# Per-image order of the layer norms in the token stages of a two-layer scan and attention kernel

**Profiler page.** The page is one execution under the profiler, slowest core; times in us unless marked ns, Lnnn a source line. Parts: engine busy times, 40 slices in busy tenths (PEclk is TensorE's granted clock), DMA queues, the critical chain, the costliest instruction groups (busy, mean ns, idle before and its releaser), DMA issues.

```text
span 11237.5 us, 132464 instructions
## 1 busy us (share of the span) xinstructions
PE 8103.7 (72%) x25660; PEld 4277.1 (38%) x25660; DVE 9079.6 (81%) x7926; ACT 4890.9 (44%) x8334; POOL 8584.2 (76%) x4788
## 2 busy tenths in 40 slices
PE   5777777766677777776667777777666777777766
PEld 2333333344333333334433333333443333333344
DVE  6899999954689999995478999999547899998954
ACT  2444444442344444444234444444423444444442
POOL 3999999931399999993149999999313999999921
PEclk9899989986789989898678998899867899899986
DMA  3666666630266656653026655665302666666620
GB/s 93 181 185 184 186 188 186 184 82 5 81 184 185 183 178 189 187 182 78 6 86 182 187 181 174 190 186 182 79 5 84 184 187 183 187 189 181 185 59 9
DMA packets 701605, 1637.38 MB, mean 146 GB/s; under 512 B 188807, under 2 KB 204488, under 8 KB 700308
## 3 DMA queue, kind: packets, MB, share of 16 engines
q1 hardware_dynamic: 654068, 1594.44, 47.2%
q10 hardware_dynamic: 47104, 38.55, 1.2%
HBM read 1590.90 MB, written 41.75 MB: 145 GB/s over the span
## 4 chain that ended last, share of the span: by engine, by line
POOL 30%; issue 26%; PE 21%; DVE 13%; DMA 5%; SPq 2%; ACT 1%; POOLq 1%; DVEq 1%; ACTq 0%
POOL arena L491 14%; POOL arena L500 7%; PE ps L1195 6%; DMA arena<-bc_scratch 4%; DVE arena L887 4%; PE ps L1291 4%; DVE arena L898 3%; PE ps L1168 3%; POOL arena L484 2%; POOL arena L481 2%; SPq L390 2%; DVE xconv L872 2%; PE ps L1320 2%; POOL arena L479 2%; POOL arena L471 2%
## 5 line engine op out<-in xcount | busy, mean ns | idle before, releaser
L887 DVE TENSOR_TENSOR_SCAN arena<-ps,carry,arena 128x784 f32<-128x784 f32 x3072 | 5604.3, 1840 | 303.8 <-POOL arena L491 264.2
L491 POOL TENSOR_TENSOR arena<-arena 128x784 f32<-128x784 f32 x3072 | 5635.4, 1864 | 115.3 <-DMA arena<-bc_scratch 113.1
L1195 PE MATMUL ps<-arena,ident 128*128 128x392 f32 x12288 | 4997.0, 544 | 0.0
L637 ACT ACTIVATE ps<-arena,negA 128x784 f32<-128x784 f32 x3072 | 2814.3, 916 | 4154.1 <-DVE arena L887 3927.8
L1195 PEld LDWEIGHTS ps<-arena,ident 128*128 128x128 f32 x12288 | 2565.0, 213 | 1540.6 <-issue 511.2
L1187 PE MATMUL ps<-arena,sel 96*128 (+1 forms) x4608 | 1280.1, 363 | 2008.1 <-DVE arena L898 1729.3
L898 DVE TENSOR_TENSOR arena<-arena,ps 128x784 f32<-128x784 f32 x2304 | 2184.3, 948 | 389.2 <-PE ps L1187 388.3
L457 POOL TENSOR_TENSOR arena<-arena,neg_half 112x4 f32<-112x4 f32 (+1 forms) x176 | 204.9, 1180 | 1890.1 <-DVE arena L1001 1705.8
L1187 PEld LDWEIGHTS ps<-arena,sel 96*128 96x128 bf16 x4608 | 357.8, 101 | 3256.9 <-DVE arena L898 2554.2
L500 POOL TENSOR_TENSOR arena<-arena 128x784 f32<-128x784 f32 x768 | 1430.4, 1862 | 106.9 <-PE ps L1195 105.5
L479 POOL TENSOR_TENSOR arena<-arena 128x784 f32<-128x784 f32 x192 | 357.2, 1861 | 519.4 <-ACT arena L593 519.4
(11 more groups left out here) (141 smaller groups left out, 6262.4 us busy)
## 6 DMA issues: line engine op xcount, KB each, us to landing
arena<-bc_scratch SPq DMA_DIRECT2D x2560, 392.0 KB
arena<-bc_scratch SPq DMA_DIRECT2D x2560, 196.0 KB
bc_scratch<-arena ACTq DMA_DIRECT2D x64, 196.0 KB, 3.7
xconv<-in_x SPq DMA_DIRECT2D x8, 1176.0 KB, 13.3
xn_scratch<-arena SPq DMA_DIRECT2D x4, 2352.0 KB, 10.6
c_scratch<-arena ACTq DMA_DIRECT2D x64, 147.0 KB, 3.9
arena<-c_scratch ACTq DMA_DIRECT2D x64, 147.0 KB, 3.1
arena<-xn_scratch SPq DMA_DIRECT2D x4, 2352.0 KB, 13.4
```

The source lines that it names most:

```text
L491: pool.tensor_tensor(hb[:, (t * N + i) % HSLOTS, :], u[:, t, :], b_sb[:, j, :], ALU.mult).then_inc(dbx_ready, 1)
L637: act.activation(dA[i % 2], dt[:, t, :], ACT.Exp, scale=negA[:, k * UPS + t * N + i:k * UPS + t * N + i + 1]).then_inc(dA_ready, 1)
L887: dve.tensor_tensor_scan(here, dA[i % 2], here, carry[:, t * N + i:t * N + i + 1], ALU.mult, ALU.add).then_inc(h_ready, 1)
L1195: mm = pe.matmul(ps[:, y_bank + h, 0:RCH], ident[:], buf[:, h * RCH:(h + 1) * RCH], start=False, stop=False, skip_group_check=True)
```

**Old kernel.**

| | before |
|---|---|
| time, median of 3 runs | 11213.32 us (11207.93 to 11217.64) |
| the profiled execution | 11239.32 us, span 11237.5 us |
| VectorE (DVE) busy | 9079.6 us, 81% |
| GpSimd (POOL) busy | 8584.2 us, 76% |
| TensorE (PE) busy | 8103.7 us, 72% |
| ScalarE (ACT) busy | 4890.9 us, 44% |
| granted TensorE clock, mean | 0.857 of full speed |

**Computes.**

```python
def _L0_conv_ref(x, ...):
    x = x + ss2d(layer_norm(x, ln1_w, ln1_b), in_proj_w, conv_w, ...)
    h = layer_norm(x, ln2_w, ln2_b)
    h = jax.nn.gelu(h @ fc1_w.T + fc1_b) @ fc2_w.T + fc2_b
    return x + h

def _L1_attn_ref(x, Wqkv, bqkv, Wff, bff):
    ...
    attn = jnp.einsum('bhnd,bhmd->bhnm', q, k) * D ** (-0.5)
    y = jnp.einsum('bhnm,bhmd->bhnd', attn, v)
    y = y.transpose(0, 2, 1, 3).reshape(B, N, E)
    return y @ Wff + bff

def _ln_t(v, eps=1e-5):
    m = jnp.mean(v, axis=-1, keepdims=True)
    s = jnp.var(v, axis=-1, keepdims=True)
    return (v - m) / jnp.sqrt(s + eps)

    x = _L0_conv_ref(x, ...)
    t = _to_tokens(x)
    t = t + _L1_attn_ref(_ln_t(t), L1_attn_Wqkv, ...)
    t = t + _L1_ffn_ref(_ln_t(t), L1_ffn_W1, ...)
```

**Change tried.** The norm's helper now takes a function that does the residual add of one image and returns the step count that its successors wait for. For image 0 VectorE does the add, sum, mean, centring, square, sum and variance; then for image 1 the add up to the centring; then it scales image 0; then it does image 1's square, sum and variance; then it scales image 1. This holds for the three norms of the token stages. In TensorE's program of the MLP step the two loops over the images, transposes and fc1, are made one: transpose and fc1 of image 0, then transpose and fc1 of image 1. The programs of ScalarE and GpSimd are as before, and every operation keeps its size.

```diff
--- before.py
+++ after.py
@@ -966,7 +966,7 @@
                         dve.tensor_tensor(yscan[:, :, cols[i]], yscan[:, :, cols[i]], sq_c[i],
                                           ALU.mult).then_inc(norm_scaled, 1)
 
-                def ln_tokens(steps, done, src, ready, n, gram=None):
+                def ln_tokens(steps, src, ready, n, before, gram=None):
 
 
 
@@ -978,30 +978,37 @@
 
                     body = cen[:, :, 0:C]
                     mean, var = stat[:, 0, :], stat[:, 1, :]
-                    for s in range(2):
-                        dve.wait_ge(steps, done + (s - 1))
+
+                    def centre(s):
+                        done = before(s)
+                        dve.wait_ge(steps, done)
                         apart(dve)
                         dve.tensor_reduce(four(mean, s), src(s), AX_X, ALU.add).then_inc(steps, 1)
-                    for s in range(2):
-                        dve.wait_ge(steps, done + (s + 1))
+                        dve.wait_ge(steps, done + 1)
                         dve.tensor_scalar(four(mean, s), four(mean, s), 1.0 / C, None, ALU.mult).then_inc(steps, 1)
-                    if gram is not None:
-                        dve.wait_ge(gram_added, gram + 1)
-                    for s in range(2):
-                        dve.wait_ge(steps, done + (s + 3))
+                        if gram is not None:
+                            dve.wait_ge(gram_added, gram + 1)
+                        dve.wait_ge(steps, done + 2)
                         dve.tensor_tensor(four(body, s), src(s), wide_stat(0, s), ALU.subtract).then_inc(steps, 1)
-                    for s in range(2):
-                        dve.wait_ge(steps, done + (s + 5))
+                        return done + 3
+
+                    def variance(s, done):
+                        dve.wait_ge(steps, done)
                         dve.tensor_tensor(four(sqt, s), four(body, s), four(body, s), ALU.mult).then_inc(steps, 1)
-                    for s in range(2):
-                        dve.wait_ge(steps, done + (s + 7))
+                        dve.wait_ge(steps, done + 1)
                         dve.tensor_reduce(four(var, s), four(sqt, s), AX_X, ALU.add).then_inc(steps, 1)
-                    for s in range(2):
-                        dve.wait_ge(steps, done + (s + 9))
+                        dve.wait_ge(steps, done + 2)
                         dve.tensor_scalar(four(var, s), four(var, s), 1.0 / C, 1e-5, ALU.mult, ALU.add).then_inc(ln_var, 1)
-                    for s in range(2):
+
+                    def scale(s):
                         dve.wait_ge(ln_rstd, n * 2 + (s + 1))
                         dve.tensor_tensor(four(body, s), four(body, s), wide_stat(2, s), ALU.mult).then_inc(ready, 1)
+
+                    variance(0, centre(0))
+                    done = centre(1)
+                    scale(0)
+                    variance(1, done)
+                    scale(1)
 
 
                 dve.memset(xT[C:C + 1, :, :], 1.0).then_inc(ones_set, 1)
@@ -1022,18 +1029,21 @@
                     def res(s):
                         return xt[:, s, ds(q * 4, 4), :]
 
-                    for s in range(2):
+                    def project(s):
                         dve.wait_ge(outproj_ready, it * 2 + (s + 1))
                         dve.tensor_tensor(res(s), res(s), tokens(3 + s), ALU.add).then_inc(ln_step, 1)
-                    ln_tokens(ln_step, done + 2, res, ln2_ready, p * 3 * NCH + q * 2, it * 2)
-                    for s in range(2):
+                        return done + 6 * s + 1
+
+                    def mixed(s):
                         dve.wait_ge(fc2_ready, it * 2 + (s + 1))
                         dve.tensor_tensor(res(s), res(s), tokens((6, 3)[s]), ALU.add).then_inc(ln_step, 1)
-                    for s in range(2):
-                        dve.wait_ge(ln_step, done + (s + 13))
+                        dve.wait_ge(ln_step, done + 12 + 7 * s + 1)
                         dve.tensor_tensor(res(s), res(s), b_f2[:].unsqueeze(1).to_broadcast([TOK, 4, C]),
                                           ALU.add).then_inc(ln_step, 1)
-                    ln_tokens(ln_step, done + 16, res, tok_ready, p * 3 * NCH + q * 2 + 1)
+                        return done + 12 + 7 * s + 2
+
+                    ln_tokens(ln_step, res, ln2_ready, p * 3 * NCH + q * 2, project, it * 2)
+                    ln_tokens(ln_step, res, tok_ready, p * 3 * NCH + q * 2 + 1, mixed)
                     if more:
                         gated_dve(q + 1)
 
@@ -1066,10 +1076,12 @@
                     def res(s):
                         return xt[:, s, ds(q * 4, 4), :]
 
-                    for s in range(2):
+                    def attended(s):
                         dve.wait_ge(att_out, it * 2 + (s + 3))
                         dve.tensor_tensor(res(s), res(s), tokens(6 + s), ALU.add).then_inc(att_step, 1)
-                    ln_tokens(att_step, it * ATT_STEPS + 2, res, ffn_ready, p * 3 * NCH + 2 * NCH + q)
+                        return it * ATT_STEPS + 6 * s + 1
+
+                    ln_tokens(att_step, res, ffn_ready, p * 3 * NCH + 2 * NCH + q, attended)
 
                 def hidden_dve(q):
                     it = p * NCH + q
```

**Predicted.** Nothing is saturated in the token stages; a chain of handoffs bounds them. About 2 us x 28 = 56 us from MLP steps, zero from attention, less some for the clock, gives 41 us: 11172 us, range 11110 to 11250.

**Effect.** Run time stayed within half a per cent, down by 0.22%.

| | before | after |
|---|---|---|
| time, median of 15 runs each | 11224.76 us (11207.93 to 11252.69) | 11199.29 us (11172.22 to 11231.23) |
| ratio, 95% interval | | 0.9978 (0.9968 to 0.9989) |
| span of the profiled execution | 11237.5 us | 11196.2 us |
| MLP loops of the four pairs, from the memset ahead of the loop to the Gram copy behind it | 261.3, 261.3, 261.4, 261.4 us | 255.4, 248.4, 251.9, 255.3 us |
| attention loop, from the Gram copy to the last result | 126.8 us | 127.6 us |

The change made the kernel 25 us faster, with 12 to 36 us inside the interval. In the two traces the MLP loops gave 34.4 us over four pairs and the attention loops took 3.2 us back.

A forecast was written before the change was run, and what follows sets the result against it.

The forecast's parts named there:

- Image 0 is ready about 2 us earlier in the first norm: Norm ahead of fc1: image 0's scale 5.2 us after its add, 2.1 us earlier; image 1's scale stays where it is.
- The split of fc1 returns that, net +0.4 us: Between the fc1 halves: a transpose and the wait for ScalarE's affine, about 1.7 us, shared before; net +0.4 us.
- The second norm gives 1.6 us a step: Norm behind fc2: image 0's scale 2.7 us earlier, image 1's 0.7; output projection starts about 1.6 us earlier.
- The clock costs some 15 of 56 us: MLP loop: a split fc1 could raise TensorE's clock later and eat half the gain; 56 us nominal became 41 us.
- The strongest way to the other side: Pause inside fc1 keeps TensorE at 1.2 GHz through fc2 and z projection; 3 us per MLP step, about 11300 us; slower 0.17.
- Staying high over the shorter pause could add, to 90 us in all: Ahead of the second transposes: a shorter idle stretch could keep TensorE's high clock, raising the gain to about 90 us.
- The attention loop: zero, within 3 us: Attention loop: both images must be scaled first; dependent single-image chain as long as the alternating pair: zero, within 3 us.

**Why the prediction was right in direction and wrong in size.**

The prediction was 11172 us, 41 us below the time then known before (11213.32 us, 3 runs). Measured was 11199.29 us against 11224.76 us in the same set of runs: 25 us less, inside the stated range, but only three fifths of the forecast gain, and less than half of the distance from the later time before to 11172 us. Of that distance 11 us come from the time before alone, which was that much lower in its first three runs.

The change acts in an MLP loop of seven steps and an attention loop of seven steps, each run four times. The 41 us were 56 us from the MLP loops, less 15 us for TensorE's clock, and nothing from the attention loops. In the traces the miss is the sum of three terms: the 56 us were 51.8 us where the clock cost nothing more (4.2 us less), the clock took 17.4 us in the first profile (2.4 us more), and the attention loops took 3.2 us more instead of nothing. That leaves 31.2 us; when the same kernel was profiled again the clock took 10.7 us and 37.9 us were left. The kernel's medians moved by 25 us (12 to 36 us) on the first occasion and by 36 us on the second; the 6 us that separate the first from its trace lie within the interval and were not resolved. The step of the prediction that failed is thus the gain of a step, summed to 2.0 us and measured at 1.7 us, and beside it the zero for the attention loop.

The main cause of what was measured: in the second norm of an MLP step, the one behind fc2, VectorE now hands image 0 over before it has finished image 1's sums, and TensorE, which idled 4.35 us for it, idles 1.74 us. From the add behind fc2 to the next step's first add the step went from 15.4 and 16.7 us in turn to 14.7 us. With that norm alone in the new order the MLP loop fell from 261.4 to 255.6 us on average and the kernel's ratio was 0.9978 (0.9968 to 0.9987), that of the whole change; with the first norm alone, the one ahead of fc1, and TensorE's split of fc1, the loop fell by 1.0 us. The whole change took 8.6 us off the loop (10.3 in a second profile). Against the gain stands TensorE's clock. A step in which both halves of fc1 ran at 1.2 GHz (4.85 us each) took 37.5 us and is called slow here; in the others, the quick ones, the second half ran at 2.4 GHz (2.52 us) and the step took 34.0 to 34.9 us. A slow step gives back nearly all, or more, of what the step had won.

Point by point:

- **Image 0 is ready about 2 us earlier in the first norm.** Right: the scale came 5.4 us after the add instead of 7.3; 5.2 had been estimated. Image 1's scale came 0.15 us later (8.32 us after image 0's add before, 8.47 after), where no change had been expected.
- **The split of fc1 returns that, net +0.4 us.** Right in the quick steps, where the part up to the add behind fc2 took 19.5 us instead of 19.8 on average. A new wait belongs to it that was not named: fc2 waits 0.48 us for gelu, since ScalarE does image 1's affine, and a table load of 1.28 us, first. The split is also not what gives the gain: with VectorE's new order and TensorE's loops as before, the MLP loops took 250.7 us in every pair and the ratio was 0.9953 (0.9936 to 0.9970), no worse than with the split.
- **The second norm gives 1.6 us a step.** Too large: 16.1 us on average became 14.7 in the steady steps, the later quick ones of a loop, 1.4 us. Image 0's scale came 6.5 us after its add instead of 9.1, 2.6 us earlier where 2.7 had been estimated, but image 1's came only 0.55 us earlier instead of 0.7, and TensorE, having idled 1.74 us for image 0, idles another 1.77 us for image 1. Together with the first norm a steady step takes 34.15 us where two steps took 71.75 us before, 1.7 us less, where 2.0 had been summed. This is the largest of the three terms of the miss: just under 13 us for a loop of quick steps alone, in which the first gains more than the others, and not 14.
- **The clock costs some 15 of 56 us.** In size that came out, at 11 to 17 us, but it was given as a mean although it is a matter of all or nothing in a step. In 5 of 24 steps of the first profile the step was slow. Two of the five were second steps of a loop, which had taken 35.6 us before and so got 1.9 us *longer*; three were first steps, which had taken 37.9 us before and so won 0.4 us, where quick ones (34.7 us) win 3.2. A loop without such steps takes 248.4 us, with two of them 255.4. If all four loops had been quick, they would have saved 51.8 us; they saved 34.4 in the first profile and 41.1 when the same kernel was profiled again. How many slow steps there are was not foreseen, and a cost near 15 us is in part luck.
- **The strongest way to the other side: the pause inside fc1 keeps the clock low through fc2 and the z projection, 3 us lost per step.** It came in 5 of 24 steps and in part: the slow step is 3.3 us longer than a steady one, but the clock rose during fc2 (at 2511.24 us, with fc2 begun at 2509.58).
- **Staying high over the shorter pause could add, to 90 us in all.** It stayed high: the second norm's first transposes took 0.59 us, where they had taken 0.94. It did not add up to much, since image 1's transposes behind the next wait were slow again (0.98 us); no step took less than 34.0 us.
- **The attention loop: zero, within 3 us.** Missed, just outside the range: it took 127.6 instead of 126.8 us in every pair, 3.2 us in all. The time from one image's add to the second image's scale was taken to be the same in either order. It is 0.2 us longer, as operations that each wait for the one before start 0.59 us apart and not 0.47. Over seven steps that would be 1.4 us a loop, and 0.8 us were measured.

The timeline of VectorE in a step of the attention loop after the change shows that:

```profile
2767.29 0.56 DVE L1081 TENSOR_TENSOR arena<-arena,ps 112x384 f32 x1 [3.57 <-PE ps L1303]
2767.99 0.55 DVE L986 TENSOR_REDUCE arena<-arena 112x4 f32 x1
2768.58 0.17 DVE L988 TENSOR_SCALAR arena<-arena 112x4 f32<-112x4 f32 x1
2768.78 0.56 DVE L992 TENSOR_TENSOR arena<-arena 112x384 f32<-112x384 f32 x1
2769.37 0.56 DVE L997 TENSOR_TENSOR arena<-arena 112x384 f32<-112x384 f32 x1
...
2772.25 0.56 DVE L992 TENSOR_TENSOR arena<-arena 112x384 f32<-112x384 f32 x1
2772.72 0.55 DVE L1005 TENSOR_TENSOR arena<-arena 112x384 f32<-112x384 f32 x1
2773.19 0.55 DVE L997 TENSOR_TENSOR arena<-arena 112x384 f32<-112x384 f32 x1
...
2775.76 0.56 DVE L1005 TENSOR_TENSOR arena<-arena 112x384 f32<-112x384 f32 x1 [1.22 <-POOL arena L457]
```

From the add at 2767.29 to the second image's scale at 2775.76 are 8.47 us; in a step of the kernel before they were 8.27 us (from 2719.03 to 2727.30).

What selects the slow steps can be read from the granted clock. Between the transpose of each image and its half of fc1 TensorE now waits 0.81 us for ScalarE. In three profiles with these pauses, two of the change itself and one with two idle matmuls of 8 columns added in each pause (0.78 us of it left), 7 of 12 loops had slow steps, 11 in all. In all 11 the clock had fallen 0.94 to 1.09 us ahead of fc1 and stayed low for 13.65 us; in all quick steps it had fallen 1.23 us or more ahead, and stayed low for 6.8 or 10.2 us. In the quick steps the clock rose just as the pause ahead of the second half began, or before. In the slow steps the pause came first, 6.54 to 6.69 us after the fall, and the clock rose only in fc2. That points to the pause as what delays the rise; it is read from the times and was tested in one loop only. With two idle matmuls of 448 columns in each pause no step of 24 was slow, the loops took 248.4 to 248.6 us and the ratio was 0.9956 (0.9941 to 0.9970). But in three of those four loops the clock fell 1.26, 1.26 and 4.77 us ahead of the first fc1, where loops are quick without filling too. In the fourth it fell 1.11 us ahead, next to the 1.00 to 1.09 us of the slow first steps, and no step of it was slow either. So it is not shown that filling removes slow steps, and one loop speaks for it.

The Trainium skill, "TensorE: Matmul & The Clock Gate", section "HAM oscillation — how this bites in real kernels", tells of waits between bursts of matmuls that let TensorE's clock fall back in every round. This case agrees in that the clock fell and rose again in every step of these loops, with TensorE idle for 4.72 us up to the first transpose of the slow step and 4.74 us in the quick one.

What stays open: why the clock falls nearer to fc1 in the first step of some MLP loops than of others, and how much of the spread of the kernel's runs (11172 to 11231 us) is this and how much the scan. Also open is whether the split of fc1 costs anything on the whole: the loops without it took 250.7 us, those with it 252.8 and 251.1 us on average in two profiles. Changing ScalarE's order, so that image 0's gelu precedes image 1's affine, was not tried, nor was VectorE's new order in the MLP loop alone with TensorE's loops as before, which by these numbers would save the 3.2 us of the attention loop as well.

**What to carry to other kernels.**

In a chain of engines, give the first half away early where the next engine is idle and waiting for it, and look at what that engine does between the halves: a split that puts a pause into its work may keep its clock low for longer, as the reading of the slow steps here suggests. Read a loop step by step, not by its mean; when steps of the same code fall into two classes, compare the duration of the same matmul in both, and where the clock fell ahead of it. A remedy is tested only by those steps that begin as the bad ones did; that the bad ones are absent from one profile says little. Where an engine needs both halves anyway before it can go on, alternate them, as the independent operations overlap.

**What the runs showed of the hardware.**

- **Dependent VectorE operations start 0.59 us apart, independent ones 0.47.** An operation on 112 x 384 takes 0.56 us. Behind one that it depends on, it starts 0.03 us after that one's end (2768.78 to 2769.37 above). Where the operation before belongs to the other image, it starts 0.47 us after that one's start: image 1's centring, image 0's scale and image 1's square came at 2772.25, 2772.72 and 2773.19. Behind the residual add, where a marker of the program comes as well, 0.70 us passed (2767.29 to 2767.99). The Trainium skill, "VectorE: DVE Perf Modes", section "The DRAIN you can't avoid", says of eight copies that a semaphore after each costs nothing over one after the last. This case agrees for the semaphore: the operations that start 0.47 us apart each raise one as well. What costs here is that an operation depends on the one just before and waits for it, 0.12 us for each.
- **The same fc1 half took 2.52, 4.73 or 4.85 us** with the same operand shapes: 4.85 us with the granted clock at 0.5 throughout, 2.52 us at 1.0, and 4.73 us where the clock rose shortly before its end.
- **A difference of 0.14 us in where the clock fell went with one of 2.8 us in the step.** With the clock's fall 1.00 to 1.09 us ahead of a loop's first fc1 the step took 37.5 us, with 1.23 to 1.28 us ahead 34.7 us.
- **An edit in one part of the program moved the times in another.** With only the second norm changed, the first part of the step, whose program was as before, took 18.9 to 21.0 us instead of 19.4 to 20.2 (the first step of each loop left out). With only the first norm changed, the attention loop, whose program was as before too, took 2 us less, at a mean clock of 0.54 instead of 0.50.
